# The last eight units of a ring-fed graph layer, instead of seven, go row tile by row tile

## What was changed

One constant: the units that go row tile by row tile at the end are 8 to 15 instead of 9 to 15. Unit 8 is no longer a whole unit ahead of the tail; its 20 matmuls are spread over the tail's loops. The number of matmuls, their operands and their banks stay; `f_hi` and `f_lo` of the eight units fill the whole ring.

```diff
 LEAD = 8
-TAIL = 7
+TAIL = 8
```

## The computation

```python
h = x @ W_sa
scores = (h @ a_left)[:, None] + (h @ a_right)[None, :]
e = where(adj != 0, exp(-leaky_relu(scores, 0.01)), 0)
x_a = (e / (sum(e, axis=1) + 1e-5)) @ h
x_b = adj @ (x @ W_gcnb) + b_gcnb
attn_a = sigmoid(concat([adj @ x, x]) @ Wa.T + ba)     # attn_b alike
out = layernorm(x + sigmoid(attn_a * x_a + attn_b * x_b))
```

## Where the time went without the edit

| | before |
|---|---|
| time, median of 3 (lowest to highest) | 180.52 us (180.47 to 180.55) |
| profiled execution: its own time | 180.86 us |
| its span in the profile | 178.8 us |
| TensorE matmul busy | 171.0 us (96%), 1462 matmuls |
| VectorE busy | 144.7 us (81%) |
| ScalarE busy | 118.7 us (66%) |
| GpSimd busy | 20.3 us (11%) |
| granted TensorE clock, mean | 0.995 |

### Profiler output for the unedited kernel

One profiled execution on the slowest core, in us unless ns is written; L12 is line 12 of the kernel. 1 busy time (PEld: TensorE's weight loads), 2 busy tenths in 40 slices (PEclk: granted clock), 3 DMA queues, 4 the chain that ended last, 5 costly groups with the idle time before them and its releaser, 6 DMA issues.

```text
span 178.8 us, 4050 instructions
## 1 busy us (share of the span) xinstructions
PE 171.0 (96%) x1462; PEld 139.3 (78%) x1462; DVE 144.7 (81%) x311; ACT 118.7 (66%) x206; POOL 20.3 (11%) x32
## 2 busy tenths in 40 slices
PE   7999999999999999999999999999999999999960
PEld 3435464888888888888888888888888888888840
DVE  1798899599999735978969679799593979999793
ACT  2376956499975729389269793890996859727350
POOL 0043300112212200000210000004000000040121
PEclk9999999999999999999999999999999999999997
DMA  5997590799999995700002000000200000003011
GB/s 147 401 213 128 82 193 4 229 172 218 209 217 213 214 181 173 301 0 2 4 0 117 0 0 0 0 0 0 117 0 4 0 0 5 0 0 122 20 39 59
DMA packets 5646, 16.92 MB, mean 95 GB/s; under 512 B 1264, under 2 KB 2048, under 8 KB 5504
## 3 DMA queue, kind: packets, MB, share of 16 engines
q0 software_dynamic: 2304, 8.39, 24.8%
q1 hardware_dynamic: 3328, 8.34, 13.1%
HBM read 23.01 MB, written 2.11 MB: 141 GB/s over the span
## 4 chain that ended last, share of the span: by engine, by line
PE 87%; DVE 4%; DMA 3%; issue 2%; POOL 1%; ACT 1%; SPq 0%; POOLq 0%; DVEq 0%
PE gcn L1019 15%; PE gcn L1021 15%; PE att L1035 15%; PE att L1029 15%; PE att L1031 15%; PE att L952 6%; PE gcn L952 4%; DMA x_t<-in_xT 3%; DVE w_lo L568 1%; POOL top_x L329 1%; ACT x_parts L388 1%; DVE x_t L718 1%; PE gcn L960 0%; DVE stats L729 0%; PE gcn L939 0%
## 5 line engine op out<-in xcount | busy, mean ns | idle before, releaser
L517 DVE SCALAR_TENSOR_TENSOR f<-f,cap,adj 128x512 f32<-128x512 f32 x64 | 45.0, 746 | 19.1 <-ACT f L364 16.5
L1019 PE MATMUL gcn<-r_hi,adj 128*128 128x258 f16 x256 | 60.0, 273 | 0.0
L1021 PE MATMUL gcn<-r_lo,adj 128*128 128x258 f16 x256 | 59.8, 272 | 0.0
L1029 PE MATMUL att<-r_hi,f_hi 128*128 128x257 f16 x249 | 59.7, 273 | 0.0
L1031 PE MATMUL att<-r_lo,f_hi 128*128 128x256 f16 x249 | 59.6, 272 | 0.0
L1035 PE MATMUL att<-r_hi,f_lo 128*128 128x257 f16 x256 | 44.6, 273 | 0.0
L364 ACT ACTIVATE f<-sl_wide,expo_b 128x512 f32<-128x512 f32 (+1 forms) x64 | 42.4, 713 | 2.3 <-DMA sl_wide<-sl_dram 2.3
L526 DVE TENSOR_TENSOR f_lo<-f,f_hi 128x1024 f16<-128x1024 f32 x32 | 39.0, 1220 | 2.1 <-ACT f_hi L371 1.3
L371 ACT CAST f_hi<-f 128x1024 f16<-128x1024 f32 x32 | 33.1, 1035 | 8.8 <-PE att L1035 4.4
L1035 PEld LDWEIGHTS att<-r_hi,f_lo 128*128 128x128 f16 x256 | 24.8, 97 | 3.7 <-DVE f_lo L526 0.5
L1019 PEld LDWEIGHTS gcn<-r_hi,adj 128*128 128x128 f16 (+1 forms) x256 | 24.9, 97 | 3.5 <-issue 0.3
(11 more groups left out here) (129 smaller groups left out, 150.4 us busy)
## 6 DMA issues: line engine op xcount, KB each, us to landing
adj<-in_adjT POOLq DMA_DIRECT2D x16, 512.0 KB, 6.9
x_r<-in_xrows SPq DMA_DIRECT2D x1, 2048.0 KB, 7.8
out_dram<-x_r SPq DMA_DIRECT2D x3, 512.0 KB, 2.7
x_t<-in_xT SPq DMA_DIRECT2D x2, 512.0 KB, 6.1
sl_wide<-sl_dram SPq DMA_DIRECT2D x1, 768.0 KB, 5.4
x_t<-in_xT SPq DMA_DIRECT2D x1, 640.0 KB, 7.6
w_f<-in_w SPq DMA_DIRECT2D x1, 512.0 KB, 4.9
out_dram<-x_r SPq DMA_DIRECT2D x4, 128.0 KB, 1.8
```

The source lines that it names most:

```text
L517: nc.vector.scalar_tensor_tensor(out=f_32[:, jt % SF, :], in0=f_32[:, jt % SF, :], scalar=cap[:, jt:jt + 1], in1=adj[:, bass.ds((b * JT + ...
L1019: nc.tensor.matmul(gcn[it][:, 0:GC], a, r_hi[:, jt, G0:RC], start=(jt == 0), stop=False, skip_group_check=True)
L1021: return nc.tensor.matmul(gcn[it][:, 0:GC], a, r_lo[:, jt, G0:RC], start=False, stop=(jt == JT - 1), skip_group_check=True)
L1029: nc.tensor.matmul(att[it][:, 0:HC], f, r_hi[:, jt, 0:HC], start=(jt == 0), stop=False, skip_group_check=True)
```

## A guess before measuring

Bound by VectorE first, TensorE after: 12 of 13 moved matmuls delay the last sums' read by 1.32 us, the 1.28 us chain stays and hides the thirteenth; sum +1.3 us, forecast 181.8 us, range 181.4 to 182.2.

## On the chip

The kernel now needs 0.91% more time.

| | before | after |
|---|---|---|
| median of all runs (lowest to highest) | 180.50 us (180.26 to 181.14) | 182.25 us (181.75 to 183.11) |
| ratio, 95% interval | | 1.0091 [1.0073, 1.0110] |
| profiled execution: own time, span | 180.86, 178.8 us | 182.77, 180.7 us |
| TensorE matmul busy | 171.0 us | 171.9 us |
| TensorE weight load busy | 139.3 us | 139.6 us |

The change made the kernel slower by 0.91%: 1.32 to 1.99 us by the interval. The work is the same and the busy times hardly differ, so the profile has to be read in the tail, the units that go row tile by row tile.

What follows compares the result with a forecast made beforehand.

Steps and rivals of the forecast that it cites:

- TensorE stopped twice: In the tail, TensorE waits for f_lo of units 12 and 13 until about 160.8 us, then again until 161.99.
- 13 x 0.11: Ahead of unit 14's low part, 52 matmuls instead of 65; TensorE's wait grows by 1.43 us.
- VectorE's records touch one another: From 157.04 to 161.93 us VectorE has no gap, so nothing TensorE does earlier brings f_lo forward.
- the read of the last row tile's sums: VectorE's read just after TensorE's last low matmul comes 1.32 us later, at 173.20 instead of 171.88.
- the 1.28 us from there to the second mix: VectorE's chain after reading the last row tile's sums stays at 1.28 us.
- the thirteenth matmul: One moved matmul belongs to the last low products, behind the last sums' read; VectorE's 1.28 us chain hides it.
- the earlier row tiles: Row tiles before the last come 0.5 to 1.1 us later and don't push further.
- the sum: All terms together over the whole kernel: +1.3 us.
- The other side of the prediction: VectorE's queue holds the last tile's chain at 171.88; VectorE and ScalarE catch up, leaving about 180.5 us; same: chance 0.07.

## Review

### Why the prediction was right, and where its range ended too early

**The cause.** VectorE makes `f_lo`, the low half of the masked exponentials, for two units at a time, and TensorE has to wait for the last two pairs of units. The change moved 13 matmuls from ahead of the wait for the last pair (units 14 and 15) to behind it, and TensorE stood idle in their place. Before the change 65 matmuls lay between the start of unit 8 and the low part of unit 14; now there are 52, as only 7 of unit 8's 20 matmuls stay ahead of the wait. As predicted, TensorE stopped twice, for the pair of units 12 and 13 and for the last pair. In the trace the idle time, beyond the 0.11 us from one matmul's start to the next, grew from 0.19 us to 1.15 + 0.46 = 1.61 us, by 1.42 us, and 13 x 0.11 is 1.43. Three experiments show that it is this wait and nothing else in the longer tail. With eight units still row tile by row tile, but row tile 2's 16 `adj` matmuls put ahead of the wait, the kernel took 180.42 us (0.9977 [0.9962, 0.9993] of the kernel before, whose runs beside it have a median of 180.94 us). With the old seven units, but 14 `adj` matmuls put behind the wait, it took 182.57 us (1.0085 [1.0055, 1.0114]). And with VectorE's work ahead of `f_lo` shortened (the residual and statistics of the block before on 16 of 256 columns), so that `f_lo` landed 2 us earlier, TensorE did not wait in the tail, and tails of eight and of seven units took 24.28 and 24.32 us, where they took 25.91 and 24.58 us with VectorE's whole work.

**VectorE does not bring f_lo forward.** The prediction held that VectorE's records touch one another up to the last subtraction, so earlier matmuls of TensorE can't help. This was so: counted from unit 7's last group of matmuls, the subtractions began after 5.36 us before the change and after 5.37 us with it, and after 5.36 and 5.37 us in the two kernels that only moved `adj` matmuls.

**Of the 13 matmuls, 12 count.** The prediction put the read of the last row tile's sums 1.32 us later and let the 1.28 us from there to the second mix stand, with the thirteenth matmul, one of the last low products, hidden beside it. Read in the traces: 1.90 us later, of which 0.58 us were there before the tail began, so 1.32; 1.28 us to the second mix in both. The whole tail, from unit 7's last matmuls to the end, grew from 24.58 to 25.91 us. The prediction also put the earlier row tiles 0.5 to 1.1 us later. That was too much: counted from unit 7, the sums of the first three were read 0.00, 0.55 and 0.58 us later, and as they don't push the last tile further, the sum did not depend on it.

**VectorE does not catch up.** The other side of the prediction, that VectorE's queue and not TensorE holds the last row tile's read, would have left 180.5 us. Before the change VectorE came to that read without a gap, just behind TensorE's last low matmul (171.57 + 0.27 = 171.84, read at 171.88), so the records alone left it open. After, it waited 0.22 us for TensorE there.

**What missed.** The sum took the part ahead of the tail as equal in every execution, and the range (181.4 to 182.2) allowed too little for it: the median, 182.25 us, is 0.05 us above it. Of the 1.91 us by which the profiled executions differ (182.77 and 180.86), the tail explains 1.33; 0.57 were there at unit 7, in code that the change leaves alone. They arose in the first 9 us: by the trace's record TensorE's clock was at its upper level (2.4 GHz) from 6.20 us on in the execution before and from 7.95 us on in the one after, and the first products took 0.80 us longer. Unit 7's last group started between 153.98 and 154.81 us in the six kernels' traces, in no order of the tail's length: 154.79 and 154.81 belong to an eight and a seven. Runs of one kernel spread accordingly, 181.75 to 183.11 after the change, and 180.33 to 181.27 in 25 later runs of the kernel before, whose median of 180.94 us lies 0.44 above the 180.50 of the six runs beside the change. The interval of the measured loss, 1.32 to 1.99 us, reaches down to the tail's 1.33. The two medians differ by 1.75 us; that the 0.42 us beyond the tail's share is this spread and not the change is likely by these traces and runs, but not shown.

**How the profile hides it.** TensorE's busy share is 96% before and 95% after, and its busy time even rose by 0.9 us for the same 1462 matmuls, nearly all of it (6.75 to 7.64 us) in the first products, ahead of 8.09 and 9.03 us. The Trainium skill, Perfetto Trace Analysis, section "Identifying the Most-Contended Engine", says that matmul busy time is no good measure of how close TensorE is to its limit, because matmuls are pipelined, and names the busy share of the weight loads as one of two better ones. The trace agrees that busy time misleads: records of 0.27 us start 0.11 us apart, so of the 1.26 us between two starts at the longer wait only 0.99 count as idle. The loads' busy share went from 78% to 77% (139.3 of 178.8 us, 139.6 of 180.7), which is the longer span and names no place; the view of waits does (0.5 and 2.1 us for `f_lo`). During the wait TensorE had `adj` matmuls of tile 2 that needed no `f_lo`, and started none from 160.18 to 161.44. The Trainium skill, TensorE: Matmul & The Clock Gate, section "Step-by-step: what each phase is for", says that matmuls stay in program order and only weight loads are pulled ahead. The trace agrees, and putting those matmuls ahead in the program removed the wait.

### What to carry to other kernels

When an order of work is changed around a wait whose releaser is bound elsewhere, count the instructions ahead of the wait, old and new: where the engine does stand waiting, the difference times the pace (here 13 x 0.11 us) is what the wait grows or shrinks by (1.42 us). Independent work (here the `adj` matmuls, which need no `f_lo`) belongs ahead of the wait; with 68 matmuls there instead of 52, the same tail of eight took 180.42 us and was no slower than the kernel before. Then follow the moved work to the last read that it holds up: only the 12 matmuls ahead of that read counted, not all 13.

### What was not expected of the hardware

The first products vary from execution to execution although their code is the same. The timeline of TensorE before:

```profile
6.15 0.38 PE L907 MATMUL gcn<-warm 128*128 128x512 f16 x1
6.37 1.88 PE L922 MATMUL att<-w_f,x_t 128*128 128x512 f32 x4
8.09 0.28 PE L930 MATMUL gcn<-peaks_w,ones 128*128 128x1 f32 x2
```

and after:

```profile
6.29 0.59 PE L907 MATMUL gcn<-warm 128*128 128x512 f16 x1
6.67 2.52 PE L922 MATMUL att<-w_f,x_t 128*128 128x512 f32 x4
9.03 0.28 PE L930 MATMUL gcn<-peaks_w,ones 128*128 128x1 f32 x2
```

The same four matmuls took 2.52 instead of 1.88 us, and what follows began 0.94 us later, of which 0.57 were left at unit 7.

The granted clock's column reads 1.00 in this stretch in both, which misleads. The trace's record of the granted clock begins, at the upper level (2.4 GHz), only at 6.20 us in the execution before and at 7.95 us in the one after; ahead of its first entry the column has no record to go by. The pace changes at the same places. In both executions the eight warm-up matmuls (128x512, f16) that start at 2.22 us follow one another every 0.43 us, and matmuls of this size every 0.22 us later on. Of the four matmuls above, the starts are 0.43 us apart throughout before; after, they are 0.85, 0.65 and 0.43 us apart, and 7.95 us falls into the second of these steps.

The six traces agree: in the three whose record begins at 4.87, 6.20 and 6.22 us, unit 7's last group starts at 154.02, 154.22 and 153.98 us; in the three where it begins at 7.60, 7.95 and 8.20 us, at 154.30, 154.79 and 154.81 us. Tails of seven and of eight units are on both sides. So the traces point to the moment at which TensorE's clock rose, though the two groups lie only 0.08 us apart at unit 7; no run set that moment by itself, and why it differs stays open.
